# Where the second half of the pair scatters is sent: beside the build of the stn2 table instead of between the gathers of the stn2 sweep

**Trace summary.** How to read it: one execution, slowest core, us unless ns; L and a number is a source line. 1 busy time by engine, 2 the same in 40 slices (tenths; PEclk the granted TensorE clock), 3 DMA queues, 4 the chain that set the end, 5 groups by cost and what they waited for, 6 DMA issues and landing times. The chain is left out here.

```text
span 12043.2 us, 88978 instructions
## 1 busy us (share of the span) xinstructions
PE 3581.6 (30%) x19867; PEld 2318.7 (19%) x19923; DVE 5716.4 (47%) x8659; ACT 2542.1 (21%) x3794; POOL 6002.3 (50%) x6000
## 2 busy tenths in 40 slices
PE   4334300375344444422222200001000200025787
PEld 3222200243111111322222200001000100023544
DVE  5333368345666666466666522223212477872111
ACT  0212135243333333111111111111111144430000
POOL 1555557200666666444444477766777566650000
PEclk9855555687555555555555555555555555558799
DMA  7000012397999999333444211111111133327799
GB/s 290 2 2 2 2 59 107 149 392 322 366 366 368 365 367 371 105 111 114 118 117 117 65 36 32 34 33 30 34 31 34 31 97 96 97 81 271 296 401 358
DMA packets 582790, 1887.74 MB, mean 157 GB/s; under 512 B 253627, under 2 KB 315490, under 8 KB 552065
## 3 DMA queue, kind: packets, MB, share of 16 engines
q0 software_dynamic: 305264, 762.32, 20.9%
q1 hardware_dynamic: 234592, 722.30, 15.5%
q10 hardware_dynamic: 42784, 401.43, 8.0%
HBM read 1170.21 MB, written 715.38 MB: 157 GB/s over the span
## 5 line engine op out<-in xcount | busy, mean ns | idle before, releaser
L2184 POOL DMA_INDIRECT ring<-tab_gat,at x2352 | 2349.7, 999 | 905.1 <-issue 850.4
L735 POOL DMA_INDIRECT ring<-z_stn,at x784 | 760.6, 970 | 1286.1 <-POOLq L742 757.3
L1885 POOL DMA_INDIRECT ring<-z_conv,at x784 | 780.5, 996 | 925.2 <-POOLq L1883 694.9
L580 POOL DMA_INDIRECT sorted<-rows,at x784 | 799.7, 1020 | 773.9 <-POOLq L578 535.2
L1558 PE MATMUL pair_acc<-pair_x_w,pair_cell 32*112 32x384 f32 (+1 forms) x1120 | 781.2, 880 | 1119.9 <-remote 456.0
L2763 PE MATMUL acc<-spot,ones 128*128 128x128 f32 x6 | 2.3, 486 | 3422.3 <-PEq L2754 1177.2
L1305 PE MATMUL acc<-tile,parts 128*96 128x448 f16 (+1 forms) x3430 | 729.5, 362 | 254.3 <-DVE parts L1229 139.1
L2295 DVE COPY peak<-peak 128x6 f32<-128x6 f32 x112 | 20.9, 186 | 1556.7 <-DMA ring<-tab_gat,at 1451.8
L2763 PEld LDWEIGHTS acc<-spot,ones 128*128 128x128 f32 x6 | 1.5, 310 | 3423.0 <-issue 3423.0
L1558 PEld LDWEIGHTS pair_acc<-pair_x_w,pair_cell 32*112 32x112 f32 x1120 | 318.3, 296 | 1581.8 <-issue 1575.2
L2219 ACT ACTIVATE weights_bank<-arg 128x168 f32<-128x168 f32 (+1 forms) x112 | 31.2, 279 | 2394.1 <-issue 2109.5
(11 more groups left out here) (545 smaller groups left out, 10568.2 us busy)
## 6 DMA issues: line engine op xcount, KB each, us to landing
tile<-adj SPq DMA_DIRECT2D x490, 784.0 KB, 21.4
z_stn<-block ACTq DMA_DIRECT2D x98, 2400.0 KB
z_conv<-pair_block ACTq DMA_DIRECT2D x224, 700.0 KB
run_gat<-out_rows SPq DMA_DIRECT2D x56, 1596.0 KB
adj<-zero SPq DMA_DIRECT2D x49, 1568.0 KB
run_basis<-out_rows SPq DMA_DIRECT2D x28, 1750.0 KB
ring<-tab_gat,at POOLq DMA_INDIRECT x2352
run_gat<-out_rows SPq DMA_DIRECT2D x56, 672.0 KB
```

The costliest lines, as they stand in the source:

```text
L580: g.indirect_dma_start(out=dest, out_offset=bass.IndirectOffsetOnAxis(ap=at[b][:, k:k + 1], axis=0), in_=rows[b][:, k, :], in_offset=None) ...
L735: g.indirect_dma_start(out=view(bufs[b], k), out_offset=None, in_=table, in_offset=bass.IndirectOffsetOnAxis(ap=at[n][b][:, k:k + 1], axis ...
L1885: g.indirect_dma_start(out=ring[b][:, k, :, :, :].rearrange("p u s o -> p (u s o)"), out_offset=None, in_=z, in_offset=bass.IndirectOffset ...
L2184: g.indirect_dma_start(out=ring[b][:, k, :], out_offset=None, in_=tab_gat, in_offset=bass.IndirectOffsetOnAxis(ap=at[b][:, k:k + 1], axis= ...
```

**Old kernel.**

| | before |
|---|---|
| time, median of 3 runs | 12071.85 us (12057.19 to 12072.22) |
| profiled execution, its time | 12044.94 us |
| its span in the profile | 12043.2 us |
| VectorE busy | 5716.4 us (47%) |
| GpSimd busy | 6002.3 us (50%) |
| TensorE busy | 3581.6 us (30%) |
| ScalarE busy | 2542.1 us (21%) |
| queue q0 (the indirect DMAs): share of 16 engines | 20.9% |
| queue q10 (table stores): share of 16 engines | 8.0% |

**Reference program.**

```python
def spline_conv(x, row, col, basis, idx, W, b):
    N = x.shape[0]
    Fout = W.shape[2]
    z = jnp.einsum('ni,kio->nko', x, W).reshape(N * K, Fout)
    gathered = z[col[:, None] * K + idx]
    msg = jnp.einsum('es,eso->eo', basis, gathered)
    out = jax.ops.segment_sum(msg, row, num_segments=N)
    deg = jax.ops.segment_sum(jnp.ones_like(msg[:, 0]), row, num_segments=N)
    return out / jnp.maximum(deg, 1.0)[:, None] + b
...
h = jnp.ones((N, 1), x.dtype)
h = jax.nn.elu(spline_conv(h, row, col, basis, idx, stn1_w, stn1_b))   # basis sweep
h = jax.nn.elu(spline_conv(h, row, col, basis, idx, stn2_w, stn2_b))   # stn2 table and sweep
h = jax.nn.elu(h @ stn3_w + stn3_b)
t = h @ stn4_w + stn4_b
new_pseudo = jnp.clip(pseudo + t[col] - t[row], 0.0, 1.0)
basis2, idx2 = spline_basis(new_pseudo)
return spline_conv(x, row, col, basis2, idx2, conv_w, conv_b)
...
summed = jax.ops.segment_sum(x[src], dst, num_segments=N)   # layers 3 and 4, here as a product with adj
```

**Patch.** The scatters of the columns 392 to 783 are sent by GpSimd in the block that builds the stn2 table. The stn2 sweep sends none, and its staging copies on VectorE (`pair_at`, `pair_val`) with their waits go. The basis sweep sends the columns 0 to 391 instead of 392 to 783. Each block with scatters ends after all its scatters have landed.

```diff
--- before.py
+++ after.py
@@ -699,7 +699,7 @@
                     v.wait_ge(dve_step, 1)
                     v.sem_inc(dve_step, -1)
 
-        def summed_sweep(gathers, ch, width, produce, dest, keep, tail, decay_in_psum=False, pool=None, pairs=None, scatter=None):
+        def summed_sweep(gathers, ch, width, produce, dest, keep, tail, decay_in_psum=False, pool=None, pairs=None):
 
             steps = J // ch // 2
             with ExitStack() as st, nc.Block() as block:
@@ -713,15 +713,6 @@
                 base = [k.base for k in c]
                 sbase = [k.base for k in cs]
                 per = 16 * ch * len(gathers)
-                if scatter:
-                    at_a, val_a = scatter
-                    some = [ch - ch // 2, ch // 2]
-                    pair_at = [sb(st, f"pair_at{b}", [P, some[b]], I32) for b in range(2)]
-                    pair_val = [sb(st, f"pair_val{b}", [P, some[b]], F16) for b in range(2)]
-                    sent = [counted(f"pairs_sent{b}") for b in range(2)]
-                    sent_base = [k.base for k in sent]
-                    for b in range(2):
-                        sent[b].base += 16 * some[b] * steps
 
                 @block.gpsimd
                 def _(g):
@@ -736,18 +727,6 @@
                                             out=view(bufs[b], k), out_offset=None, in_=table,
                                             in_offset=bass.IndirectOffsetOnAxis(ap=at[n][b][:, k:k + 1], axis=0)
                                         ).then_inc(c[b].sem, 16)
-                                    if scatter and k % 2 == 0 and k // 2 < some[b]:
-                                        if k == 0:
-                                            g.wait_ge(sem(f"pairs_staged{b}"), 1)
-                                            g.sem_inc(sem(f"pairs_staged{b}"), -1)
-                                        g.indirect_dma_start(
-                                            out=adj, out_offset=bass.IndirectOffsetOnAxis(ap=pair_at[b][:, k // 2:k // 2 + 1], axis=0),
-                                            in_=pair_val[b][:, k // 2:k // 2 + 1], in_offset=None).then_inc(sent[b].sem, 16)
-                    if scatter:
-                        for b in range(2):
-                            g.wait_ge(sent[b].sem, sent_base[b] + 16 * some[b] * steps)
-                            g.wait_ge(sem(f"pairs_staged{b}"), 1)
-                            g.sem_inc(sem(f"pairs_staged{b}"), -1)
                     if pool:
                         pool(g)
 
@@ -829,20 +808,11 @@
 
                 @block.vector
                 def _(v):
-                    def stage_pairs_of(b, col):
-                        v.tensor_scalar(pair_at[b][:, :], at_a[:, bass.ds(col, some[b])], 0, None, ALU.bitwise_or)
-                        v.tensor_copy(pair_val[b][:, :], val_a[:, bass.ds(col, some[b])]).then_inc(dve_step, 1)
-                        v.wait_ge(dve_step, 1)
-                        v.sem_inc(dve_step, -1)
-                        v.sem_inc(sem(f"pairs_staged{b}"), 1)
                     v.memset(tail[:, :], 0.0)
                     v.memset(decay[:, :, 0:1], 0.0).then_inc(dve_step, 1)
                     v.wait_ge(dve_step, 1)
                     v.sem_inc(dve_step, -1)
                     v.sem_inc(sem("decay_cleared"), 1)
-                    if scatter:
-                        for b in range(2):
-                            stage_pairs_of(b, b * some[0])
                     for b in range(2):
                         v.sem_inc(sem(f"sums_taken{b}"), 1)
                     with v.Fori(0, steps) as it:
@@ -873,12 +843,6 @@
                             v.tensor_copy(tail[:, :], sums[b][:, :, ch - 1]).then_inc(dve_step, 1)
                             v.wait_ge(dve_step, 1)
                             v.sem_inc(dve_step, -1)
-                            if scatter:
-                                v.wait_ge(sent[b].sem, it * (16 * some[b]) + (16 * some[b] + sent_base[b]))
-                                v.sem_inc(dve_step, 1)
-                                v.wait_ge(dve_step, 1)
-                                v.sem_inc(dve_step, -1)
-                                stage_pairs_of(b, it * ch + (ch + b * some[0]))
                     for b in range(2):
                         v.wait_ge(sem(f"sums_taken{b}"), 1)
                         v.sem_inc(sem(f"sums_taken{b}"), -1)
@@ -1137,7 +1101,7 @@
             for k in range(first, end):
                 g.indirect_dma_start(out=adj, out_offset=bass.IndirectOffsetOnAxis(ap=at_a[:, k:k + 1], axis=0),
                                      in_=val_a[:, k:k + 1], in_offset=None).then_inc(sem("pairs_sent"), 16)
-            g.wait_ge(sem("pairs_sent"), 16 * (end - first))
+            g.wait_ge(sem("pairs_sent"), 16 * end)
 
         class Adjacency:
 
@@ -1758,10 +1722,14 @@
                     for k in row_:
                         a.wait_ge(k.sem, k.base)
 
-        def stage_z(arr, kin, w_dram, fo, z):
+        def stage_z(arr, kin, w_dram, fo, z, pool):
 
             with ExitStack() as st, nc.Block() as block:
                 table = SplineTable(st, arr, kin, w_dram, fo, z)
+
+                @block.gpsimd
+                def _(g):
+                    pool(g)
 
                 @block.sync
                 def _(sp):
@@ -1779,7 +1747,7 @@
                 def _(a):
                     table.scalar(a)
 
-        def stage_spline_sweep(z, fo, starts, w8, keep, run, tail, ch, table=None, scatter=None):
+        def stage_spline_sweep(z, fo, starts, w8, keep, run, tail, ch, table=None):
 
             with ExitStack() as st:
                 span = KD * SLOTS + SLOTS + 2
@@ -1817,7 +1785,7 @@
 
                 def whole(buf, k):
                     return buf[:, k, :, :].rearrange("p u o -> p (u o)")
-                summed_sweep([(z, starts, ring, whole)], ch, fo, produce, run, keep, tail, pairs=pairs, scatter=scatter)
+                summed_sweep([(z, starts, ring, whole)], ch, fo, produce, run, keep, tail, pairs=pairs)
 
         def stage_conv_sweep(z, units_, tt, spread, pseudo, key, deg, keep, run, tail):
 
@@ -3060,7 +3028,7 @@
                             v.wait_ge(dve_step, 1)
                             v.sem_inc(dve_step, -1)
                         summed_sweep([], CH, K3, produce, run_basis, keep_s, tail, True,
-                                     lambda g: scatter_pairs(g, at_a, val_a, J // 2, J))
+                                     lambda g: scatter_pairs(g, at_a, val_a, 0, J // 2))
                     got = node_sums(st, run_basis, end_s, open_s, tail, K3)
                     yield "basis"
                     linear(got, K3, W("L0_gnn_stn1_w")[:, :], H1, h1)
@@ -3070,7 +3038,7 @@
                     vector_stage(act1)
                     stage_elu(h1)
                 yield "h1"
-                stage_z(h1, H1, t["L0_gnn_stn2_w"], H1, z_stn2)
+                stage_z(h1, H1, t["L0_gnn_stn2_w"], H1, z_stn2, lambda g: scatter_pairs(g, at_a, val_a, J // 2, J))
                 h1_scope.close()
                 stn2_scope = ExitStack()
                 w8 = sb(stn2_scope, "w8", [P, J, 8])
@@ -3080,7 +3048,7 @@
                 with ExitStack() as st:
                     tail = sb(st, "tail", [P, H1])
                     stage_spline_sweep(z_stn2, H1, cell_i, w8, keep_s, run_stn2, tail, SEVEN,
-                                       (xcur, FX, t["L0_gnn_conv_w"], FX, z_conv), (at_a, val_a))
+                                       (xcur, FX, t["L0_gnn_conv_w"], FX, z_conv))
                     stage_stn_relay(run_stn2, end_s, start_s, open_s, tail, rdeg, tt)
                 stn2_scope.close()
                 pair_scope.close()
```

**Outcome.** Run time went up by 2.9%.

The changed kernel takes 12403.56 us (median of 8 runs, 12391.65 to 12428.63), the kernel before, measured beside it, 12061.39 us (median of 8). The ratio is 1.0287, 95% interval 1.0273 to 1.0301: the change makes the kernel 342 us slower.

A forecast was written before the change was run, and what follows sets the result against it. Transfers were taken to set the pace where the change acts. 12072 us less 47 in the stn2 sweep plus 15 beside the table build gave 12040 us, 8 times in 10 between 11970 and 12110 us.

The forecast's parts named there:

- That transfers bound both stretches: stn2 sweep and stn2 table build: DMA transfers set the pace, engines busy 0.94 of 1917 us and 0.92 of 606 us.
- The price beside the table: Table build: 392 scatters, 512 us issued alone, fit into 606 us; 15 us charged for taking turns with stores.
- The gain in the sweep: stn2 sweep: 9 us of scatter packets plus 38 us, a third of 115 us idle, about 47 us less.
- The way to slower that was named: Table build: scatters alternate with stores by packet and land late, kernel about 12150 us; slower by over 0.2% given 0.20.
- The rest: Basis sweep: the first half of the scatters beside it stays as many; no term in the sum.

**Why the prediction was wrong.**

**The main cause.** The kernel became 342 us slower because TensorE delivers the products of the table many times more slowly while GpSimd issues indirect DMAs one after another, most of them 1.27 us apart: a plane of the table took 22.4 us, where the build before did one in 2.5 us (601.8 us for 245 planes). Beside the table build GpSimd did so for some 520 us, and the build, whose 98 stores wait for these matmuls, took 1032 us and not 602. Without these scatters the kernel takes 0.9895 of the time before. With 196 of them in one row the ratio is 1.0069, with the same 196 in pairs with pauses 0.9902. With gathers in their place it took 12386 us, and with GpSimd filling a tile instead 11888 us (one run each), where the kernel before takes 12004 to 12005 us and the one with GpSimd idle 11882 us. What the two engines share below that was not found.

**That transfers bound both stretches: right.** Transfers set the pace of both, the sweep at a DMA share of 0.94 and the build at 0.92. Without the scatters the build stayed at 601 us, and the sweep went to a share of 0.99.

**The price beside the table: the step that failed.** The prediction said that 392 scatters take 512 us when issued alone, that this fits into a stage of 606 us in which GpSimd is idle, and charged 15 us for turns on the DMA engines. The scatters did fit: the last was issued 590 us before the last store of the table. But "GpSimd is idle there" was taken to mean "what it does there is free", with the DMA engines as the one thing shared; what the scatters do to TensorE stood in the sum at nothing, without a reason. The build got 431 us longer, and its first store came 57 us later, 50 of them between the issue of the first plane and that store (9.7 us before, 60.0 after). The basis sweep, from which the price was taken, has no matmul at all, so its rows could not show what scatters do to one. The same trace had a stretch that could. In the stage that sorts the edges, ahead of both sweeps, GpSimd scatters the rows of `sorted` 1.27 us apart while TensorE makes the product `found` (56 matmuls in bf16) and VectorE waits for it. The first time no DMA of GpSimd was under way: TensorE issued four of these matmuls every 0.17 us, and VectorE had the product 2.64 us after the first of them. In the next step, from 212.41 us on, it took 14.7 us, and TensorE's own starts were slow: four matmuls every 1.42 us. The granted clock was 1.00 in both steps. In 45 of the 56 steps VectorE waited 12.2 to 14.8 us for the product:

```profile
200.00 0.28 PE L567 MATMUL found<-parts,lo_rows 128*128 128x49 bf16 x3 [0.93 <-PEq L547]
...
202.64 0.87 DVE L468 TENSOR_TENSOR prod<-found,hot_hi 128x686 f32<-128x686 f32 x1 [6.25 <-DVEq L467]
...
216.83 0.20 PE L567 MATMUL found<-parts,lo_rows 128*128 128x49 bf16 x1 [1.10 <-issue]
...
218.26 0.20 PE L567 MATMUL found<-parts,lo_rows 128*128 128x49 bf16 x1 [1.10 <-issue]
...
227.10 0.87 DVE L468 TENSOR_TENSOR prod<-found,hot_hi 128x686 f32<-128x686 f32 x1 [13.36 <-DVEq L467]
```

No run took the scatters out of that stage, so there the cause is read from the trace and not shown by an experiment.

**The gain in the sweep: right in kind, too small.** Predicted were 47 us, 9 us of packets and a third of the 115 us in which the DMA engines idled. The gathers took 124 us less from first to last, and without the scatters beside the table the whole kernel was 1.05% faster than before (122 us between the medians). So nearly the whole idle share could be won, not a third. The change took out the scatters and the staging copies of VectorE together; no run tells which of the two did it.

**The way to slower that was named: wrong in its mechanism.** It had the scatters take turns with the stores of the table, so that they land late and the stage ends with them, at 12150 us. A store of 2400 KB still moved within about 6 us of its issue, and the scatters ended long before the stage did. The time came out 250 us above that as well.

**The rest held.** The basis sweep with the other half of the scatters was as long as before (512 us from first to last scatter before, 514 us after).

By the terms as measured in the profiled executions: -124 us in the sweep, +431 us in the build, +57 us ahead of its first store, +15 us behind the sweep, together +379 us there, and +342 us in the medians. The 15 us behind the sweep have no cause that was looked for.

**What to carry to other kernels.**

An idle engine is not free room: before work is moved beside a stage, look for every stretch of the trace in which these two kinds of work already run together, and measure how long the engine that waits for them waits. Here there were two: in the sorting stage the results of matmuls came many times late, in the stn2 sweep none was seen late, but there they were fetched so late that it would hardly show. So a stretch that looks clean settles little, and a small part of the move is worth measuring first. Where matmuls set the pace, leave real pauses between GpSimd's indirect DMAs: 196 in pairs cost nothing that the ratio resolves, 196 in one row 1.7%. And the gain was there to be had: with no scatter between the gathers the sweep ran 124 us faster, so a place for them where TensorE rests is worth looking for. The sorting stage itself, where VectorE waited 734 us in all for `found`, is another place to try pauses; no run did.

**What the runs showed of the hardware.**

- With GpSimd's indirect DMAs mostly 1.27 us apart, TensorE's fp32 products came at 14.0 ns a column, 22.4 us for a plane of 1600 columns; before, a plane was done and its copy begun 1.67 us after the issue. It was the same for scatters of 2-byte values and for gathers of 4-byte values.
- It does not begin with the DMAs at once. In the changed kernel the scatters ran from 2292.7 us, but the first matmuls beside them, seven transposes, were not slow: ScalarE copied them 1.85 us after their issue, as in the kernel before (2301.24 to 2303.09 us). The first plane then took 12.4 us to ScalarE's copy and every later one about 22.4.

```profile
2308.34 1.73 PE L1626 MATMUL planes<-ident,tiles 128*128 128x128 f32 x7 [33.94 <-issue]
...
2310.19 0.59 ACT L1692 COPY turned<-planes 128x512 f32<-128x512 f32 x1 [17.06 <-issue]
...
2311.86 5.62 PE L1640 MATMUL planes<-wsb,turned 64*128 64x384 f32 x16 [1.79 <-ACTq L1697]
```

- It does not end with the last DMA at once. The last scatter was issued at 2814.4 us. ScalarE's copies, each of which ends a plane, then came at 2817.87, 2839.57 and 2842.46 us: one more plane took 21.7 us with no scatter beside it, and the next 2.9 us. With 196 scatters in one row, the last at 2485.5 us, the slow plane ended at 2509.39 us, and the one behind it was ready for VectorE 0.10 us later, though 1152 columns lie between the two signals. So at the end of a slow stretch the even 14.0 ns a column doesn't hold, and whether part of the delay lies in the signals and not in the matmuls stays open.

```profile
2817.87 1.73 ACT L1657 COPY block<-planes 128x384 f32<-128x384 f32 x4 [22.18 <-ACTq L1708]
...
2839.57 0.91 ACT L1657 COPY block<-planes 128x384 f32<-128x384 f32 x2 [19.97 <-ACTq L1708]
...
2842.46 0.91 ACT L1657 COPY block<-planes 128x384 f32<-128x384 f32 x2 [1.98 <-ACTq L1708]
```

With 196 scatters in one row:

```profile
2509.39 0.91 ACT L1657 COPY block<-planes 128x384 f32<-128x384 f32 x2 [20.08 <-ACTq L1708]
2509.49 1.95 DVE L1657 COPY block<-planes 128x384 f32<-128x384 f32 x4 [5.35 <-DVEq L1676]
```

- The sorting stage of the kernel before, shown above, adds bf16 matmuls to the list. Its one short wait, 3.0 us, fell 10 us after a pause of 10.7 us in GpSimd's scatters; the 28 scatters in one row that followed that pause left VectorE waiting 23.4 us for the next product.
- The stn2 sweep of the kernel before also has GpSimd's DMAs and matmuls side by side, and there the matmuls of `z_conv` were not seen slowed. But this sweep tests it poorly. ScalarE began to copy the first of three planes 3.2 us after its issue (TensorE's own modelled rows put the three at 8.31 us), and that was 4.6 us after GpSimd's DMAs had begun again behind a pause. They come there in rows of about 20, some 1.27 us apart, with pauses of some 5 to 7 us. The two planes behind it were fetched only at 3536.17 and 3538.59 us, when ScalarE was done with other work, so results that came late by several us would not show.

```profile
3522.83 8.31 PE L1558 MATMUL pair_acc<-pair_x_w,pair_cell 32*112 32x384 f32 x12 [2.57 <-PEq L1555]
...
3525.99 1.67 ACT L1595 COPY pair_block<-pair_acc 112x384 f32<-112x384 f32 x4 [1.26 <-ACTq L1591]
```

- The Trainium skill ("SBUF — State Buffer", section "Who interferes with whom") says that TensorE and ScalarE never wait on another engine for SBUF, and that only VectorE and GpSimd share ports. The run in which GpSimd filled a tile, 844 ns of writing each time, agrees: TensorE was undisturbed. The runs with indirect DMAs show TensorE held up all the same. They don't show that it is a port of SBUF that it waits for, so whether the sentence fails here is open, but nobody should conclude from it that TensorE is safe from what GpSimd does.
